# Layer 0's edge lanes in two stacked halves, and an output stage in chunks of seven tiles

**Profiler page.** How to read it: one execution, slowest core, us unless ns; L and a number is a source line. 1 busy time by engine, 2 the same in 40 slices (tenths; PEclk the granted TensorE clock), 3 DMA queues, 4 the chain that set the end, 5 groups by cost and what they waited for, 6 DMA issues and landing times. The chain is left out here.

```text
span 4303.2 us, 115593 instructions
## 1 busy us (share of the span) xinstructions
PE 3940.5 (92%) x25974; PEld 3174.0 (74%) x25975; DVE 3634.9 (84%) x9448; ACT 3070.0 (71%) x10156; POOL 2796.8 (65%) x2787
## 2 busy tenths in 40 slices
PE   7899999999998749999999999999999999929899
PEld 3566666666667438888888888888888888828885
DVE  7688888888885839999999999999999999967773
ACT  3577777777774428888888888888888888836661
POOL 1777777777770147777777777777777777616650
PEclk9899999999999769999999999999999999969995
DMA  3333333232331134343333343333333333327761
GB/s 112 82 71 71 71 72 70 69 69 69 69 69 47 43 78 109 107 109 108 107 107 106 106 110 108 106 106 107 107 108 108 105 107 107 99 89 223 215 184 38
DMA packets 489097, 424.53 MB, mean 99 GB/s; under 512 B 260243, under 2 KB 394558, under 8 KB 488894
## 3 DMA queue, kind: packets, MB, share of 16 engines
q0 software_dynamic: 119808, 204.63, 18.8%
q1 hardware_dynamic: 367934, 218.88, 18.1%
q10 hardware_dynamic: 1280, 0.15, 0.0%
HBM read 330.90 MB, written 92.43 MB: 98 GB/s over the span
## 5 line engine op out<-in xcount | busy, mean ns | idle before, releaser
L275 POOL DMA_INDIRECT e_rows<-table,e_src x832 | 857.0, 1030 | 298.9 <-issue 206.4
L636 POOL DMA_INDIRECT e_msg<-table_src,e_ends x832 | 850.0, 1022 | 286.5 <-issue 265.9
L646 POOL DMA_INDIRECT e_far<-table_dst,e_ends x832 | 824.8, 991 | 253.5 <-issue 245.9
L679 PE MATMUL psum<-ident,e_q 128*128 128x128 f32 (+1 forms) x4992 | 704.5, 278 | 114.0 <-ACT e_t L796 88.5
L796 ACT COPY e_t<-psum 128x512 f32<-128x512 f32 (+1 forms) x1248 | 688.6, 588 | 147.6 <-PE psum L679 147.0
L679 PEld LDWEIGHTS psum<-ident,e_q 128*128 128x128 f32 (+1 forms) x4992 | 552.7, 139 | 280.1 <-ACT e_t L796 238.4
L322 PE MATMUL psum<-e_msg,e_sel 128*128 128x384 f32 x2048 | 705.3, 487 | 1.5 <-DVE agg L428 1.5
L322 PEld LDWEIGHTS psum<-e_msg,e_sel 128*128 128x128 f32 x2048 | 382.3, 190 | 208.5 <-DVE e_msg L420 2.7
L312 PE MATMUL psum<-e_fc,e_hid 65*128 65x192 f32 x2048 | 405.3, 341 | 0.0
L312 PEld LDWEIGHTS psum<-e_fc,e_hid 65*128 65x128 f32 x2048 | 329.3, 191 | 99.5 <-issue 99.2
L356 ACT ACTIVATE e_x<-e_rows,e_sh 128x160 f32 x1024 | 351.8, 417 | 59.7 <-DVE e_msg L415 59.5
(11 more groups left out here) (240 smaller groups left out, 9383.7 us busy)
## 6 DMA issues: line engine op xcount, KB each, us to landing
values<-e_outv SPq DMA_DIRECT2D x208, 320.0 KB
s_value<-values SPq DMA_DIRECT2D x208, 320.0 KB, 3.3
e_rows<-table,e_src POOLq DMA_INDIRECT x832
e_rbf<-in_ea_q SPq DMA_DIRECT2D x208, 64.0 KB
e_msg<-table_src,e_ends POOLq DMA_INDIRECT x832
e_far<-table_dst,e_ends POOLq DMA_INDIRECT x832
e_embed<-in_ea_h SPq DMA_DIRECT2D x256, 40.0 KB
e_y<-in_ea_g SPq DMA_DIRECT2D x208, 36.0 KB
```

What stands on the lines that cost most here:

```text
L275: pool.indirect_dma_start(out=rows[:, par, lane, :], out_offset=None, in_=k.table0[:, :], in_offset=bass.IndirectOffsetOnAxis(ap=src[:, pa ...
L636: pool.indirect_dma_start(out=msg[:, par, lane, :], out_offset=None, in_=k.table_src[:, :], in_offset=bass.IndirectOffsetOnAxis(ap=ends[:, ...
L646: pool.indirect_dma_start(out=far[:, slot, lane, :], out_offset=None, in_=k.table_dst[:, :], in_offset=bass.IndirectOffsetOnAxis(ap=ends[: ...
L679: ins = pe.transpose(turn_ps[bank][0:m, lane * P:(lane + 1) * P], src[:, lane, lo:lo + m], k.ident[:, :])
```

**Timings so far.**

| what | before |
|---|---|
| median of three runs | 4312.07 us |
| the profiled execution's own time | 4305.01 us |
| span of its profile | 4303.2 us |
| busy PE / DVE / ACT / GpSimd | 92% / 84% / 71% / 65% |
| mean granted TensorE clock | 0.959 |
| layer 0's edge stage, first to last addition to a window's total | 149.2 to 1330.5 us |
| output stage, about | 4203 to 4303 us |

**Reference program.**

```python
# layer 0, each edge
w = silu(edge_embed @ fc_w1 + fc_b1) @ fc_w2 + fc_b2        # 8 -> 64 -> 192
w_ss, w_sv, w_vs, w_vv = w[:, :64], w[:, 64:128], w[:, 128:160], w[:, 160:]
m0_a = w_ss * xs[src] * sh0
m1_a = (w_sv * xs[src])[:, :, None] * sh1[:, None, :]
m1_b = w_vs[:, :, None] * xv[src] * sh0[:, None, None]
m0_b = w_vv * einsum('emc,ec->em', xv[src], sh1) / sqrt(3)
agg = segment_sum(concat([m0_a, m0_b, m1_a, m1_b]), dst)     # 384 columns
# layer 1, end
agg = segment_sum(alpha * h, dst)       # alpha = ex / (den[dst] + 1e-16)
out = node + concat([agg_s @ Wps, einsum('ncx,cd->ndx', agg_v, Wpv)])
```

**Change tried.** In layer 0's edge stage the four lanes are treated as two halves of two lanes. The first weight matrix is placed twice, block-diagonally, so that one product of 16 rows and 128 columns makes the hidden layer of both halves, one above the other on 128 partitions; Silu runs on 128x256 elements where it ran on 64x512. The second weight matrix is held twice, on partitions 0 to 63 and 64 to 127, and the weight products alternate between the halves. The bias no longer is a row of the product: ACT copies it into the weight bank ahead of each product, which adds to it. ACT's order of work and its lags change, the selection matrix is compared with an iota that lies in PSUM, and GpSimd copies source indices two groups earlier.

```diff
-        fc1, b1 = sb("fc1", [EH, HID]), sb("b1", [HID, 1])
-        fc2 = sb("fc2", [HID + 1, WN0])
...
+        fc1, b1 = sb("fc1", [EH, 2 * HID]), sb("b1", [2 * HID, 1])
+        fc2, b2 = sb("fc2", [2 * HID, WN0]), sb("b2", [P, WN0])
...
-        hid = sb("hid", [HID + 1, 2, GE])
+        hid = sb("hid", [2 * HID, 2, 2 * P])
...
-        hid_ps = k.psum[0:HID, :].rearrange("p (b n) -> p b n", n=512)[:, 6:8, 0:2 * P]
+        hid_ps, iota_ps = k.bank(6)[:, 0:2 * P], k.bank(7)[:, 0:P]
...
+                sp.dma_start(src_all[:, 0:GROUPS, :], a["src_p"].rearrange("p (g l) -> p g l", l=LANES)).then_inc(s_src_all, 16)
+                sp.wait_ge(s_fc1, 1)
+                for q in range(2):
+                    half = slice(q * HID, (q + 1) * HID)
+                    sp.dma_start(fc1[q * NB0:(q + 1) * NB0, half], a["L0_gnn_fc_w1"]).then_inc(s_weights, 16)
+                    sp.dma_start(b1[half, :], a["L0_gnn_fc_b1"].rearrange("(n a) -> n a", a=1)).then_inc(s_weights, 16)
+                    sp.dma_start(fc2[half, :], a["L0_gnn_fc_w2"]).then_inc(s_weights, 16)
+                sp.dma_start(b2[:, :], a["L0_gnn_fc_b2"].rearrange("(a n) -> a n", a=1).to_broadcast([P, WN0])).then_inc(s_weights, 16)
...
+                        k.wait(pool, s_src, i // H + (par // H + 2) if isinstance(i, int) else (i + par + 2 * H) >> 2)
...
+                        if par % H == H - 2 and lane == LANES - 1:
+                            n = (par + 2) % R
+                            for q in range(n, n + H):
+                                k.wait(pool, s_gather[q], left(i + (par + 2 - n), q, R, LANES))
+                            pool.tensor_copy(src[:, n:n + H, :], src_all[:, bass.ds(g + 2, H), :]).then_inc(s_src, 1)
...
-                    for q in range(2):
-                        r = slice(32 * q, 32 * q + NB0)
-                        ins = pe.matmul(hid_ps[:, q, :], fc1[r, :], embed[r, par, :], start=True, stop=True)
-                    ins.then_inc(s_hid, 1)
+                    pe.matmul(hid_ps, fc1[:, :], embed[:, par, :], start=True, stop=True).then_inc(s_hid, 1)
                 def weights(i, par):
                     pe.wait_ge(s_hidS, i + (par + 1))
-                    wait(pe, s_vec, (i + (par - 1)) * NV)
-                    for lane in range(LANES):
-                        ins = pe.matmul(w_ps[par % 2][:, lane, 0:WN0], hid[:, par % 2, lane * P:(lane + 1) * P], fc2[:, :],
-                                        start=True, stop=True)
+                    pe.wait_ge(s_bias, i + (par + 1))
+                    for l in range(2):
+                        for q in range(2):
+                            half = slice(q * HID, (q + 1) * HID)
+                            ins = pe.matmul(w_ps[par % 2][:, 2 * q + l, 0:WN0], hid[half, par % 2, l * P:(l + 1) * P], fc2[half, :],
+                                            start=False, stop=True, skip_group_check=True)
                     ins.then_inc(s_wps, 1)
...
-                pe.wait_ge(s_weights, 80)
-                pe.wait_ge(s_ones, 1)
+                pe.wait_ge(s_weights, 112)
+                for q in range(2):
+                    for lane in range(LANES):
+                        ins = pe.matmul(w_ps[q][:, lane, 0:WN0], k.ident[:, :], fc2[:, :], start=(lane % 2 == 0), stop=True,
+                                        skip_group_check=True)
+                ins.then_inc(s_cleared, 1)
                 sweep(pe, STEPS, step, 3, unroll=U)
             @block.scalar
             def _(act):
-                act.wait_ge(s_weights, 80)
+                act.wait_ge(s_weights, 112)
+                act.wait_ge(s_cleared, 1)
                 def silu(i, par):
                     act.wait_ge(s_hid, i + (par + 1))
                     wait(act, s_wps, i + (par - 1))
-                    act.activation(hid[0:HID, par % 2, :].rearrange("p (b n) -> p b n", b=2), hid_ps[:, :, :],
-                                   ACT.Silu, bias=b1[:, 0:1]).then_inc(s_hidS, 1)
+                    act.activation(hid[:, par % 2, :], hid_ps, ACT.Silu, bias=b1[:, 0:1]).then_inc(s_hidS, 1)
+                def bias(i, par):
+                    wait(act, s_vec, (i + (par - 1)) * NV)
+                    act.copy(w_ps[par % 2][:, :, 0:WN0],
+                             bc(b2[:, :].rearrange("p (a n) -> p a n", a=1), [P, LANES, WN0])).then_inc(s_bias, 1)
...
                 def steps(i, groups, n=U):
                     for par in range(n):
-                        j, q = back(i, par, 2, U)
+                        if live(i, par, STEPS):
+                            silu(i, par)
+                        j, q = back(i, par, 1, U)
                         if live(j, q, STEPS):
                             times_y0(j, q, groups[par])
-                        j, q = back(i, par, 3, U)
+                        j, q = back(i, par, 2, U)
                         if live(j, q, STEPS):
                             far_lanes(j, q)
                         if live(i, par, STEPS):
-                            silu(i, par)
-                steps(0, (0, 0) + loaded(act, k.step_group, 0, U - 2, 0, GROUPS - 1, COUNTED))
+                            bias(i, par)
+                steps(0, loaded(act, k.step_lag, 0, U, 0, GROUPS - 1, COUNTED))
                 with act.Fori(U, STEPS - U + 1, U) as i:
-                    steps(i, loaded(act, k.step_group, i - 2, U, 0, GROUPS - 1, COUNTED))
-                steps(STEPS, loaded(act, k.step_group, STEPS - 2, 2, 0, GROUPS - 1, COUNTED), 3)
+                    steps(i, loaded(act, k.step_lag, i, U, 0, GROUPS - 1, COUNTED))
+                steps(STEPS, loaded(act, k.step_lag, STEPS, 2, 0, GROUPS - 1, COUNTED), 2)
             @block.vector
             def _(dve):
+                dve.tensor_copy(iota_ps, k.iota[:, :]).then_inc(s_iota, 1)
+                dve.wait_ge(s_iota, 1)
...
                     done(dve.scalar_tensor_tensor(sel[:, t], bc(dst[:, par, :].rearrange("p (l a) -> p l a", a=1), [P, LANES, P]),
                                                   k.step_base[:, bass.ds(i + par, 1)],
-                                                  bc(k.iota[:, :].rearrange("p (a n) -> p a n", a=1), [P, LANES, P]),
+                                                  bc(iota_ps.rearrange("p (a n) -> p a n", a=1), [P, LANES, P]),
                                                   ALU.subtract, ALU.is_equal))
```

```diff
+    C, T, TP = 7, 3, 4
+    NCH = W // C
+    run = lambda c: slice(c * C, (c + 1) * C)
     with ExitStack() as ctx:
         sb = lambda name, shape, dt=F32: k.sb("o_" + name, shape, dt, ctx)
         rden = sb("rden", [P, W, HEADS])
+        turned = sb("turned", [P, T, 2 * P])
+        outb = sb("outb", [P, 2 * C, D])
         s_chain = k.sem("o_chain")
+        s_scaled, s_turn, s_turned, s_prod, s_out = [k.sem("o_" + n) for n in ("scaled", "turn", "turned", "prod", "out")]
+        s_store = [k.sem(f"o_store{q}") for q in range(2)]
+        turn_ps, prod_ps = [k.bank(q) for q in range(T)], [k.bank(T + q) for q in range(TP)]
         with nc.Block() as block:
             @block.sync
             def _(sp):
+                def store(lo, hi, m, sem):
+                    out = a["out"][lo * P:(hi - 1) * P + m, :]
+                    if m == P:
+                        sp.dma_start(out.rearrange("(j p) d -> p j d", p=P),
+                                     outb[:, lo % (2 * C):lo % (2 * C) + hi - lo, :]).then_inc(sem, 16)
+                    else:
+                        sp.dma_start(out, outb[0:m, lo % (2 * C), :]).then_inc(sem, 16)
+                for c in range(NCH):
+                    lo, hi = c * C, (c + 1) * C
+                    if hi < W:
+                        sp.wait_ge(s_out, hi)
+                        store(lo, hi, P, s_store[c % 2])
+                    else:
+                        sp.wait_ge(s_out, hi - 1)
+                        store(lo, hi - 1, P, s_store[c % 2])
+                        sp.wait_ge(s_out, hi)
+                        store(hi - 1, hi, N - (W - 1) * P, s_store[c % 2])
+                for q in range(2):
+                    sp.wait_ge(s_store[q], 16 * ((NCH - q + 1) // 2) + (16 if q == (NCH - 1) % 2 else 0))
             @block.tensor
             def _(pe):
+                def turn(w):
+                    t = w % T
+                    pe.wait_ge(s_scaled, w // C + 1)
+                    wait(pe, s_turned, 2 * (w - T + 1))
+                    pe.transpose(turn_ps[t][:, 0:P], sums[:, w, 0:P], k.ident[:, :])
+                    pe.transpose(turn_ps[t][0:D - P, P:2 * P], sums[:, w, P:D], k.ident[:, :]).then_inc(s_turn, 1)
+                def product(w):
+                    pe.wait_ge(s_turned, 2 * (w + 1))
+                    wait(pe, s_out, w - TP + 1)
+                    pe.matmul(prod_ps[w % TP][:, 0:D], turned[:, w % T, 0:P], wt[:, 0, :], start=True, stop=False)
+                    pe.matmul(prod_ps[w % TP][:, 0:D], turned[0:D - P, w % T, P:2 * P], wt[0:D - P, 1, :],
```

(98 more changed lines are left out.)

**Predicted.** Layer 0's edge step was taken as bound by a two-step loop, 8.2 us or 4.1 per step, 4.25 with handovers: 0.4 us less, times 256 steps, 102 us; output stage 0 to 5 us. Predicted 4205 us, range 4140 to 4290.

**Effect.** The edit saved 2.4% of the run time.

After the change the kernel takes 4209.79 us (median of four runs, 4206.12 to 4216.73) against 4312.69 us (median of four) beside it: a ratio of 0.9761, 95% interval 0.9744 to 0.9778, 103 us less. The profiled execution has a span of 4204.3 us.

A forecast was written before the change was run, and what follows sets the result against it.

The forecast's parts named there:

- its ground: Layer 0's edge loop: hidden products already overlap in two array halves, four records of 399 ns filling 0.65 us, not 1.6.
- The step that failed: Layer 0's edge loop: PE needs 3.8 to 4.0 us per step, so a loop over two steps sets 4.25 us.
- a loop of messages, bias copy, weight products and sums: Layer 0's edge loop: 3.88, 0.80, 0.8 and 2.75 us, together 8.2 us over two steps, 4.1 us per step.
- handovers: Layer 0's edge loop: passing work between engines brings the expected step from 4.1 to 4.25 us.
- The single hidden product: Layer 0's edge loop: one hidden product takes about 0.45 us of PE per step, against 0.65 us before.
- The sums "stay": Layer 0's edge loop: PE's sums keep their cost of 2.75 us per step.
- The way to the other side: Layer 0's edge loop: halves don't overlap, PE stays at 4.65 us, late bias copy adds 0.15 us per step: 4350 us.
- The output stage: Final stage: extra banks, one scaling per seven tiles and fewer stores save 0 to 5 us, as waits hardly exist.
- one chance in five that the clock would rise: Output stage: a denser feed brings PE's clock to 1.00 and saves some 40 us; chance one in five.

**Why the prediction was right in its total and partly wrong in its mechanism.**

**The total.** Forecast were 4205 us and a step of layer 0's edge stage of 4.25 us instead of 4.65; measured were 4209.79 us and 4.25 us, a ratio of 0.9761 (0.9744 to 0.9778).

**The main cause** is that layer 0's weight products, 64 rows each, run side by side in the two halves of TensorE's rows. From their start to the start of the sums it is 0.85 us, where 65-row products took 1.40 us. With all of them put on the same half the interval was 1.49 us and the kernel took 4379.68 us in one run, 170 us more than with both halves and slower than the kernel before the change. The forecast, 0.8 to 1.1 us for these products, held, and so did its ground, that the two hidden products of before already overlapped. The Trainium skill says in "TensorE: Matmul & The Clock Gate", Part 3, that matmuls in distinct row groups of the array run concurrently; the traces agree, with eight records in 0.92 us side by side and 1.56 us on shared rows.

**The step that failed** is what sets the pace. The forecast put PE at 3.8 to 4.0 us per step, and let a loop of messages, bias copy, weight products and sums, 4.1 us or 4.25 with handovers, set it. But without the copy of the bias the kernel took 4210.15 us (0.9778, 0.9759 to 0.9798), with the copy sent into a tile that nobody reads 4206.60 us, and every step stayed at 4.25 us: the loop and ACT's extra work cost nothing. PE alone needs 4.25 us. Two terms of its sum were too small. The single hidden product was put at 0.45 us and takes 0.62 us to the next group (0.58 before): one product in place of two gave nothing. The sums "stay", it was said, and grew from 2.68 to 2.78 us. The terms as they were written even add up to 4.0 to 4.3 us (0.45, 0.8 to 1.1, 2.75); how 3.8 to 4.0 comes of them is not said. That the number was right is luck: a PE put too fast and a loop that seemed to bind met in it.

The loop itself was sized about right; it lay just below PE. With the hidden product padded with zeros to 64 rows, steps in which only PE counted fell to 4.05 us, and then the copy held them: the weight products started 0.15 us after its end in 173 of 186 steps, and steps of 4.07 and 4.34 us took turns. Whether the messages, as the forecast had it, or ACT's order of work hold the copy up there stays open.

**Why PE needs more than its columns.** Between products that contract another class of rows (16, 64, 128) PE loses time. The kernel before passed two such borders per step, from sums to hidden and from hidden to weights; from 65-row weights to 128-row sums no weight load waited. The change makes a third, from weights to sums. With the weights on one half, serial as before, the two intervals at that border were 0.09 us (1.49 against 1.40) and 0.10 us (2.78 against 2.68) longer than before the change, 0.19 us together. With the hidden product padded to 64 rows, the class of the weights behind it, and no copy in the way, the time from hidden to sums fell from 1.48 to 1.28 us, by 0.20. So each of these two borders costs about 0.2 us (the one from sums to hidden was not measured by itself), and the third one took back 0.19 of the 0.64 us (1.49 to 0.85 us) that the halves gave; with the 0.05 us that the hidden product lost, 0.40 us are left, as measured. The forecast had no term for borders. The Trainium skill says in "TensorEngine Tiling (Array Packing)", Tiling Modes, Key Properties, that changing the tiling mode drains the engine; the time lost at these borders agrees with it, while that it is a drain the traces don't show.

**The way to the other side** in the forecast, halves that don't overlap, was priced at 4350 us: PE at the old 4.65 us and a late copy for 0.15 us more. The run with all weight products on one half took 4380 us, so the price was near, but by luck. Its step of 4.90 us is longer than before by the new border (0.19 us) and the hidden product (0.05 us); the copy was not late there, as the weight products followed the hidden ones after the same 0.62 us.

**The output stage** was forecast at 0 to 5 us, with one chance in five that the clock would rise. The clock stayed at 0.50, PE worked through 62 records in 20 us as before, and with the old output stage put back the kernel took 4206.18 us, ratio 0.9763 (0.9746 to 0.9780). More banks, fewer stores and one scaling per seven tiles removed work from engines that PE wasn't waiting for.

**What to carry to other kernels.**

Two products of 64 rows that lie on different halves of the partitions share TensorE's time, which is worth stacking data for when PE is the busy engine. Here they also wrote different PSUM banks; whether that is needed was not tried. Price the result from the starts of PE's groups, with about 0.2 us for each border between products of another row class. Test a loop that seems to set the pace by taking one link out before believing it: here the right total came from a loop that was not yet the limit. And look at what else is nearly full: with PE's part of a step at 4.05 us in place of 4.25 the kernel was no faster (4216.56 us with the copy, 4221.87 us without), because the loop through the copy took 4.20 us and GpSimd's gathers 4.22 us or more.

**What the runs showed of the hardware that was not expected.**

- A border between products of 64 and 128 contracted rows cost TensorE 0.19 us at the full clock: 0.09 us between the two groups, and 0.10 us between the first and the second record of the next. Between 65 and 128 rows there was none: the first sum started 0.16 us after the last weight record, the spacing inside the weights. So 64 rows in place of 65 cost 0.19 us per step as long as nothing ran side by side.
- In one run without the copy of the bias and with both products on 64 rows, hidden and weight products overlapped each other on the timeline, and undisturbed steps were 4.05 us long. The kernel still took 4221.87 us: a step's length on the timeline of one stretch is no forecast of the stage.
- GpSimd's gathers mostly have a gap of 0.30 us between them (555 of 615 gaps from 300 to 1100 us after the change), which the profile shows as idle. Their mean time isn't fixed: 1033 ns before, 981 ns after, 1007 ns with the hidden product on 64 rows, though the median over the stage is 946 or 947 ns in all of them. Why the mean differs stays open.
